# One decoder layer on one core: denominators of cross attention in quarters, quotients inside self-attention, a rewritten last stage

## The chip, the cores and the metric

The kernel runs on one core of a Trainium2 chip, as one program. The metric is device time in microseconds. TensorE (PE) multiplies matrices into PSUM, VectorE (DVE), ScalarE (ACT) and GpSimd (POOL) work on tiles of 128 partitions, and SyncE (SP) issues all of the DMA transfers named here, in the order of its program. Engines wait for each other by semaphores only.

## The reference, cut to what matters

```python
x = x + self_attention(layernorm(x))                       # x: 2 x 1024 x 512
x = x + cross_attention(layernorm(x), ctx, ctx, mask)      # ctx: 2 x 2048 x 512, mask: 2 x 1024 x 2048
x = x + ffn(layernorm(x))

# self_attention: 16 heads of 64; q and k of each head divided by their norm and scaled
attn = softmax(einsum('bhid,bhjd->bhij', q, k) * 64 ** -0.5); out = (attn @ v) @ Wo + bo
# cross_attention: 16 heads of 32, no bias
attn = where(mask == 0, -1e9, einsum('bhqd,bhkd->bhqk', q / 32 ** 0.5, k)); out = (softmax(attn) @ v) @ w_o.T
# ffn: 64 units s, each with 16 hidden numbers
s = x @ Win + bin; h = relu(s[..., None] * W1 + b1); g = einsum('btmh,mh->btm', h, W2) + b2; out = g @ Wout + bout
```

Softmax is computed here without subtracting the maximum: exponentials, their product with the values, and their sums (the denominators) are formed apart, and divided at some later place.

## The kernel before, in words

Five stages follow each other, with a barrier between them; activations go through DRAM scratch from one to the next.

**Self-attention** (`self_attention`): layer norm, then 16 units u, a pair of heads in one batch each. In a unit TensorE projects q, k, v (three products of F32R parts: high x high, low x high, high x low; "F32R" is a type of reduced width, a fp32 number is kept as a high and a low part), makes scores for 8 key tiles j, multiplies the exponentials (`probs`) with the values into `o_ps`, and at the end multiplies the sums of the exponentials (`pacc`, which VectorE adds up) with a matrix of ones (L472): that gives the denominators in `m_ps`, a bank that the next projection overwrites (L418). ScalarE copies `o_ps` to `o_sb` (L549) and the denominators to `den_sb` (L555), and SP stores both. Projection of unit u + 1 runs inside unit u.

**Context projections** (`context_projections`): K and V of the context for cross attention, 4 chunks of 512 tokens of each batch. ScalarE casts to the high parts (`c_whi`, `c_hi`), VectorE subtracts to get the low ones (`c_wlo`, `c_lo`, L1173 to L1183). VectorE also takes the minimum of 32 tiles of the mask (512 KB each), and at the start inverts the self-attention's denominators (L1178), which SP stores as 1/denominator. K goes to DRAM as fp32.

**Output projection "b"** (`output_projection`): 4 chunks of 512 tokens. The attention's output is loaded in 2 halves (`boraw`, 1 MB), 1/denominator is broadcast over partitions by DMA (`brbc`, 16 x 512 KB), VectorE or GpSimd multiplies them (L1551), ScalarE makes the high part (L1802), VectorE the low one (L1663), TensorE projects (L1858 to L1860), VectorE adds the residual and does the layer norm, TensorE transposes, and projects cross attention's queries (`bz_ps`, stored as fp32 `bq`).

**Cross attention** (`cross_attention`): 8 groups `it` (4 heads in one batch), each 32 steps s: 2 halves f of the queries (512 each) x 16 key tiles j. A step on TensorE is `scores` (4 fp32 products of 32 rows, into slots `sc_ps` of 2 heads; 3 slots) and `values` of the step before; on ScalarE two exponentials of 128 x 1024 (L1408); on VectorE two additions into `acc` (L1434), in 13 of 16 steps, two of which, j = 7 and 13, TensorE sums instead (L1362) by products with ones. At a half's end TensorE multiplies `acc` by ones (L1369), VectorE copies output and denominators, and SP stores both.

**Last stage "e"**: `output_projection` again, with the cross attention's output, its own denominators (loaded, inverted, stored, broadcast), w_o, residual, layer norm and the feed-forward network: units (`ez_ps`), 8 relus on ScalarE from `essb` (L1826) that VectorE gathers with weights (`egsb`, L1723, L1727), and the last product (L1927).

`exact_attention` runs only if a flag asks for it, for which the data of this case gives no reason.

## Time and profile before

| what | value |
|---|---|
| median of 3 runs | 2074.2 us (2070.83 to 2078.05) |
| the profiled execution | 2076.75 us, of which its span is 2075.0 |
| granted TensorE clock, mean of the span | 0.953 |
| busy in the span | PE 1842.4, DVE 1263.2, ACT 1097.1, POOL 205.3 us |
| DMA | 145.59 MB |
| stages, us from the span's start | layer norm to 38, self-attention to 836, context to 1060, projection b to 1240 and its drain to 1272, cross attention to 1901, last stage to 2075 |

A span begins with the first instruction and ends with the last one. In the lines below, a name as `d_sc<-d_q,d_k` is the output and the inputs of an instruction, L1342 its line in the kernel, and what stands in brackets is how long the engine was idle before it, and what released it. An execution's time is its span and 1.75 us around it.

### The profile page before, as it was taken

The page shows a single profiled execution, that of the slowest core. Times are in us where ns is not written, and L with a number is a line of the kernel's source. Part 1 is how long each engine was busy: PE and PEld are TensorE (multiplying, and loading weights), DVE is VectorE, ACT ScalarE, POOL GpSimd, SP SyncE. Part 2 cuts the span into 40 slices and gives each one's busy share as a digit, 9 for nine tenths or more (in the row PEclk, how much of TensorE's full clock was granted, in tenths as well). Part 3 has the DMA queues.
Part 4 walks back from the last instruction along what each step waited for, and adds up shares of the span by engine and source line. Part 5 has one row for each costly group of instructions (what it writes and reads, how often), then busy time and mean ns, then how long its engine had stood idle before and what let it go on. Part 6 is the DMA issues. An engine that isn't in the chain of part 4 may idle for free. (4 is left out here: it accounts for less than half of the span.)

```text
span 2075.0 us, 31315 instructions
## 1 busy us (share of the span) xinstructions
PE 1842.4 (89%) x10816; PEld 1013.9 (49%) x10816; DVE 1263.2 (61%) x1484; ACT 1097.1 (53%) x1379; POOL 205.3 (10%) x115
## 2 busy tenths in 40 slices
PE   5799999999999999599937887999999999996754
PEld 4666666666666664377736673222222222221632
DVE  6355555555555556344426644887877878875685
ACT  2355555555555556343311224877877878874222
POOL 1111111111111110000005310000000000000421
PEclk9899999999999999799969998999999999998977
DMA  3000000000000000566799713011011011001621
GB/s 112 1 26 11 27 10 25 10 25 20 25 16 20 25 11 12 194 218 222 244 232 205 180 66 138 7 62 57 6 62 57 6 62 57 6 11 43 174 65 56
DMA packets 91827, 145.59 MB, mean 70 GB/s; under 512 B 9040, under 2 KB 55120, under 8 KB 89680
## 3 DMA queue, kind: packets, MB, share of 16 engines
q1 hardware_dynamic: 91728, 144.23, 22.9%
q8 instruction: 67, 1.10, 0.2%
q14 instruction: 32, 0.26, 0.0%
HBM read 101.74 MB, written 42.47 MB: 70 GB/s over the span
## 5 line engine op out<-in xcount | busy, mean ns | idle before, releaser
L1408 ACT ACTIVATE d_p<-d_sc 128x1024 f32<-128x1024 f32 x512 | 496.4, 1022 | 138.5 <-PE d_sc L1342 126.6
L1434 DVE TENSOR_TENSOR d_acc<-d_acc,d_p 128x1024 f32<-128x1024 f32 x384 | 443.3, 1220 | 86.8 <-ACT d_p L1408 86.7
L1342 PE MATMUL d_sc<-d_q,d_k 32*128 32x512 f32 x2048 | 332.7, 647 | 21.7 <-ACT d_p L1408 8.4
L543 ACT ACTIVATE probs<-sc_ps 128x1024 f32<-128x1024 f32 x256 | 248.3, 1022 | 93.7 <-PE sc_ps L445 80.4
L1354 PE MATMUL d_ops<-d_p,d_v 128*32 128x512 f32 x2048 | 274.2, 608 | 1.2 <-ACT d_p L1408 1.2
L645 DVE TENSOR_TENSOR pacc<-pacc,probs 128x1024 f32<-128x1024 f32 x192 | 226.4, 1221 | 41.6 <-ACT probs L543 41.6
L456 PE MATMUL o_ps<-probs,qkv 128*64 128x512 f32 x1024 | 247.7, 605 | 0.0
L1342 PEld LDWEIGHTS d_sc<-d_q,d_k 32*128 32x128 f32 x2048 | 113.5, 184 | 242.9 <-ACT d_p L1408 125.7
L609 DVE TENSOR_REDUCE ss<-sq 128x8 f32<-128x512 f32 x64 | 43.9, 686 | 252.3 <-ACT qkv L527 252.3
L418 PE MATMUL m_ps<-w_hi,xnT_hi 128*128 128x384 f32 x512 | 181.3, 354 | 12.9 <-DVE klo L630 8.4
L420 PE MATMUL m_ps<-w_hi,xnT_lo 128*128 128x384 f32 x512 | 174.7, 341 | 0.0
L419 PE MATMUL m_ps<-w_lo,xnT_hi 128*128 128x384 f32 x512 | 174.4, 341 | 0.0
L526 ACT ACTIVATE sq<-m_ps 128x256 f32<-128x256 f32 x128 | 49.2, 385 | 229.4 <-PE m_ps L420 229.4
L391 POOL TENSOR_TENSOR nrm<-ss,half 128x8 f32<-128x8 f32 x64 | 104.9, 1639 | 648.4 <-DVE ss L609 648.4
L1354 PEld LDWEIGHTS d_ops<-d_p,d_v 128*32 128x32 f32 x2048 | 40.4, 108 | 197.7 <-ACT d_p L1408 162.2
L418 PEld LDWEIGHTS m_ps<-w_hi,xnT_hi 128*128 128x128 f32 x512 | 98.5, 192 | 56.0 <-issue 42.4
L456 PEld LDWEIGHTS o_ps<-probs,qkv 128*64 128x64 f32 x1024 | 62.2, 136 | 118.0 <-issue 117.6
L445 PE MATMUL sc_ps<-qhi,khi 64*128 64x512 f32 x512 | 115.1, 445 | 0.4 <-ACT probs L543 0.4
L445 PE MATMUL sc_ps<-qhi,klo 64*128 64x512 f32 x512 | 101.5, 390 | 0.0
L445 PE MATMUL sc_ps<-qlo,khi 64*128 64x512 f32 x512 | 101.3, 390 | 0.0
L419 PEld LDWEIGHTS m_ps<-w_lo,xnT_hi 128*128 128x128 f32 x512 | 98.6, 193 | 0.0
L420 PEld LDWEIGHTS m_ps<-w_hi,xnT_lo 128*128 128x128 f32 x512 | 98.3, 192 | 0.0
(175 smaller groups left out, 2354.3 us busy)
## 6 DMA issues: line engine op xcount, KB each, us to landing
c_mask<-mask SPq DMA_DIRECT2D x34, 512.0 KB, 5.3
c_raw<-ctxT SPq DMA_DIRECT2D x10, 1024.0 KB, 7.6
attnT_dram<-o_sb SPq DMA_DIRECT2D x16, 512.0 KB, 2.7
k_dram<-c_k SPq DMA_DIRECT2D x32, 256.0 KB, 7.4
v_dram<-c_v SPq DMA_DIRECT2D x32, 256.0 KB, 4.7
boraw<-attnT_dram SPq DMA_DIRECT2D x8, 1024.0 KB, 18.7
brbc<-rsum_dram SPq DMA_DIRECT2D x16, 512.0 KB, 18.3
d_k<-k_dram SPq DMA_DIRECT2D x8, 1024.0 KB, 5.0
```

The lines of the kernel that those rows point to most:

```text
L391: pool.tensor_tensor(nrm[:, k % 2, :], ss[:, k % 2, :], half8[:], ALU.pow).then_inc(s_nrm, 1)
L418: pe.matmul(m[:, 0:W3], xnT_hi[:, c, tok], w_hi[:, c, :], start=(c == 0), stop=False)
L419: pe.matmul(m[:, 0:W3], xnT_hi[:, c, tok], w_lo[:, c, :], start=False, stop=False)
L420: last = pe.matmul(m[:, 0:W3], xnT_lo[:, c, tok], w_hi[:, c, :], start=False, stop=(c == DC - 1))
L445: last = pe.matmul(sc_ps[f][:, h * HALF:(h + 1) * HALF], k_st[par][own, keys], q_st[par][own, q], start=(c == 0), stop=(c == 2))
L456: last = pe.matmul(o_ps[64 * h:64 * h + 64, q], qkv[par][:, j, 2 * P + 64 * h:2 * P + 64 * h + 64], probs[j % 2][f][:, h * HALF:(h + 1) * ...
L543: act.activation(probs[j % 2][f][:], sc_ps[f][:], ACT.Exp, scale=DH ** -0.5).then_inc(s_pr, 1)
L645: dve.tensor_tensor(acc[:], acc[:], probs[j % 2][f][:], ALU.add).then_inc(s_acc, 1)
L1342: last = pe.matmul(sc_ps[q % NS][:, h * HALF:(h + 1) * HALF], k_sb[par][own, j * P:(j + 1) * P], q_sb[par][own, f * HALF:(f + 1) * HALF], ...
L1354: last = pe.matmul(o_ps[32 * h:32 * h + 32, :], v_sb[par][:, j, 32 * h:32 * h + 32], probs[s % NP][:, h * HALF:(h + 1) * HALF], start=(j = ...
L1408: act.activation(probs[s % NP][:, pair * 2 * HALF:(pair + 1) * 2 * HALF], sc_ps[q % NS][:], ACT.Exp, scale=DK ** -0.5).then_inc(s_pr, 1)
L1434: dve.tensor_tensor(acc[f][:, cols], acc[f][:, cols], probs[s % NP][:, cols], ALU.add).then_inc(s_acc, 1)
```

## The change

Self-attention: ScalarE's copy of the denominators goes, VectorE inverts them instead (`invert_sums`), behind the unit's other work. SP spreads the result: 4 row stores to DRAM, their landing, 2 loads that broadcast it over 64 partitions each (`r_bc`). VectorE multiplies `o_sb` by it in the next unit, before key tile 4 (`quotient`), and only then SP stores the output. VectorE also takes the mask's 32 minima, two in each unit, from one buffer, and before the last pair of units SP loads the first weights and context of the next stage (`load_first`, 2 MB).

```diff
+                def spread(u, p, b):
+
                     sp.wait_ge(s_dsb, u + 1)
...
+                            sp.dma_start(rsum1_dram[b, p, h:h + 1, f * HALF:(f + 1) * HALF],
+                                         rden_sb[r:r + 1, :]).then_inc(s_dst, 16)
+                    sp.wait_ge(s_dst, 64 * (u + 1))
...
+                        sp.dma_start(r_bc[64 * h:64 * h + 64, :],
+                                     rsum1_dram[b, p, h:h + 1, :].to_broadcast([64, N])).then_inc(s_rb, 16)
...
-                def collect_sums(u, first=False):
-                    act.wait_ge(s_den, u + 1)
...
-                    act.activation(den_sb[:], m_ps[0][:], ACT.Copy).then_inc(s_dsb, 1)
...
+                def invert_sums(u, first=False):
+                    dve.wait_ge(s_den, u + 1)
+                    if not first:
+                        dve.wait_ge(s_dst, 64 * u)
+                    dve.reciprocal(rden_sb[:], m_ps[0][:]).then_inc(s_dsb, 1)
...
+                            if j == 4 and not f0:
+                                quotient(u - 1)
+                            if j in (2, 7):
+                                mask_minimum(u, j // 4)
...
                         if not last:
                             squares(u + 2, 0)
+                        invert_sums(u, f0)
...
+                quotient(2 * PAIRS - 1)
```

Context projections: no minima and no inversion; K is stored as high and low parts (ScalarE `k_hi`, VectorE's subtraction for `k_lo`), and SP loads only the second weights and context. Projection b: no broadcast, no quotient; the queries too are stored as high and low parts (`low_queries` on VectorE), 2 x 16 stores.

Cross attention: keys and queries come as high and low F32R parts (4 MB of loads for a group instead of 2.5), and a step's scores are three rounds of four products. One wait stands ahead of them for both slots, and they run two steps ahead of the values instead of one. There are 8 `probs` buffers for 4. VectorE adds 128 x 2048 at once. The steps whose sums TensorE takes are j = 6 and 11; their products, and those of `acc`, are done in quarters of 128 columns, one quarter in a step. VectorE inverts the denominators and multiplies the output by them in the next half, after the addition of j = 3.

```diff
-                for pair in range(2):
-                    q = 2 * s + pair
...
-                        last = pe.matmul(sc_ps[q % NS][:, h * HALF:(h + 1) * HALF], k_sb[par][own, j * P:(j + 1) * P],
-                                         q_sb[par][own, f * HALF:(f + 1) * HALF], start=True, stop=True)
-                    last.then_inc(s_sc, 1)
...
+                r = group(par, s, 1)
+                if r >= NS:
+                    pe.wait_ge(s_pr, exps_done(i, r - NS))
...
+                for c, (k, q) in enumerate(((k_hi, q_hi), (k_hi, q_lo), (k_lo, q_hi))):
+                    for h in range(4):
+                        own = slice(h * DK, (h + 1) * DK)
+                        slot = sc_ps[group(par, s, h // 2) % NS]
+                        last = pe.matmul(slot[:, (h % 2) * HALF:(h % 2 + 1) * HALF], k[par][own, j * P:(j + 1) * P],
+                                         q[par][own, f * HALF:(f + 1) * HALF], start=(c == 0), stop=(c == 2))
+                last.then_inc(s_sc, 1)
...
-                dve.tensor_copy(den_sb[f][:], den_ps[:]).then_inc(s_dsb, 1)
...
+                dve.reciprocal(den_sb[f][:], den_ps[:]).then_inc(s_dsb, 1)
+                dve.wait_ge(s_osb, NH * it + f + 3)
+                dve.wait_ge(s_dsb, NH * it + f + 3)
+                dve.tensor_tensor(o_sb[f][:], o_sb[f][:], den_sb[f][:], ALU.mult).then_inc(s_quot, 1)
```

Last stage: a function of its own, `feed_forward`, with loads two chunks deep, no denominators, relus that read the units from PSUM (the bias folded into a shift), the output's bias added by TensorE, and this order on VectorE and TensorE:

```diff
+            for n in range(CHUNKS):
+                residual(n, 0)
+                if n + 1 < CHUNKS:
+                    low(n + 1, 0)
+                residual(n, 1)
+                if n >= 2:
+                    for t in range(TC):
+                        result(n - 2, t)
+                if n + 1 < CHUNKS:
+                    low(n + 1, 1)
+                if n >= 1:
+                    low_transposed(n - 1)
+                residual(n, 2)
+                if n >= 1:
+                    for j in range(4):
+                        gather(n - 1, j)
+                residual(n, 3)
+                variance(n)
+                if n >= 1:
+                    for j in range(4, HH):
+                        gather(n - 1, j)
+                normalise(n)
...
+            for n in range(CHUNKS):
+                project(n, 0)
+                project(n, 1)
+                if n >= 2:
+                    outputs(n - 2)
+                if n >= 1:
+                    transpose(n - 1)
+                project(n, 2)
+                if n >= 1:
+                    units(n - 1)
+                project(n, 3)
```

VectorE at the end of the second unit of self-attention, before (L609 is the squares' sum for the unit after the next, L642 the first addition of the next unit):

```order
L645 TENSOR_TENSOR pacc<-pacc,probs 128x1024 x2
L609 TENSOR_REDUCE ss<-sq 128x8
L642 TENSOR_TENSOR pacc<-probs 128x1024 x2
L614 TENSOR_SCALAR nmax<-nrm 128x8
L616 RECIPROCAL rn<-nmax 128x8
```

and now:

```order
L673 TENSOR_TENSOR pacc<-pacc,probs 128x1024 x2
L637 TENSOR_REDUCE ss<-sq 128x8
L679 RECIPROCAL rden_sb<-m_ps 128x512
L670 TENSOR_TENSOR pacc<-probs 128x1024 x2
L642 TENSOR_SCALAR nmax<-nrm 128x8
L644 RECIPROCAL rn<-nmax 128x8
```

The inversion of the denominators (L679) has come between the squares and the next unit's first addition.

TensorE in cross attention, before, in steps around one whose sums it takes:

```order
L1342 MATMUL d_sc<-d_q,d_k 128x512 x2
L1354 MATMUL d_ops<-d_p,d_v 32x512 x4
L1362 MATMUL d_dps<-d_p,ones 32x512 x4
L1342 MATMUL d_sc<-d_q,d_k 128x512 x2
L1336 REGISTER_ALU
L1342 MATMUL d_sc<-d_q,d_k 128x512 x2
```

and now, in two neighbouring steps:

```order
L1374 MATMUL d_sc<-d_qhi,d_khi 128x512 x4
L1374 MATMUL d_sc<-d_qlo,d_khi 128x512 x4
L1374 MATMUL d_sc<-d_qhi,d_klo 128x512 x4
L1387 MATMUL d_ops<-d_p,d_v 32x512 x4
L1395 MATMUL d_dps<-d_p,ones 32x128 x4
L1374 MATMUL d_sc<-d_qhi,d_khi 128x512 x4
L1374 MATMUL d_sc<-d_qlo,d_khi 128x512 x4
```

The scores stand as three rounds of four, and a quarter of a sum (`32x128`) behind the values in place of a whole one.

VectorE in cross attention, where a half's output and denominators are collected behind its last addition, before:

```order
L1440 COPY d_o<-d_ops 128x512
L1427 REGISTER_ALU
L1429 REGISTER_ALU
L1430 TENSOR_TENSOR d_acc<-d_p 128x1024
L1427 REGISTER_ALU
L1430 TENSOR_TENSOR d_acc<-d_p 128x1024
L1445 COPY d_den<-d_dps 128x512
```

and now:

```order
L1490 COPY d_o<-d_ops 128x512
L1482 TENSOR_TENSOR d_acc<-d_p 128x2048
L1485 TENSOR_TENSOR d_acc<-d_acc,d_p 128x2048 x2
L1494 RECIPROCAL d_den<-d_dps 128x512
L1497 TENSOR_TENSOR d_o<-d_o,d_den 128x512
L1485 TENSOR_TENSOR d_acc<-d_acc,d_p 128x2048 x10
```

The copy of the denominators has become an inversion and a product, three additions into the next half.

## Rows read from the trace of the kernel before

**Rows 1.** Busy time of each engine by stage; the last columns: granted clock, DMA share, GB/s.

```profile
38.00:836.00 798.00, 780.34 (x4480) 499.00 (x4480) 430.18 (x616) 423.14 (x622) 104.97 (x65) 0.99 0.06 19
...
1060.00:1240.00 180.00, 136.12 (x579) 110.89 (x580) 92.37 (x101) 36.34 (x43) 54.90 (x14) 0.86 0.72 158
...
1272.00:1901.00 629.00, 613.21 (x4480) 165.92 (x4476) 500.96 (x451) 496.41 (x512) 0.37 (x1) 0.99 0.11 39
1901.00:2075.00 174.00, 90.04 (x336) 62.08 (x336) 111.08 (x149) 41.17 (x57) 37.76 (x15) 0.79 0.35 100
```

**Rows 2.** Timeline of one step of cross attention: start, duration, engine, line.

```profile
1602.82 1.94 ACT L1408 ACTIVATE d_p<-d_sc 128x1024 f32<-128x1024 f32 x2 [0.32 <-PE d_sc L1342]
1603.69 1.33 PE L1342 MATMUL d_sc<-d_q,d_k 32*128 32x512 f32 x8
1604.96 0.64 PE L1354 MATMUL d_ops<-d_p,d_v 128*32 128x512 f32 x4
1605.02 1.02 ACT L1408 ACTIVATE d_p<-d_sc 128x1024 f32<-128x1024 f32 x1 [0.26 <-PE d_sc L1342]
```

**Rows 3.** Groups of instructions by form: count, busy us, mean ns, idle before.

```profile
L1434 DVE TENSOR_TENSOR d_acc<-d_acc,d_p 128x1024 f32<-128x1024 f32 x384 | 443.3, 1220 | 86.8 <-ACT d_p L1408 86.7
...
L1362 PE MATMUL d_dps<-d_p,ones 128*32 128x512 f32 x256 | 33.3, 592 | 0.0
...
L616 DVE RECIPROCAL rn<-nmax 128x8 f32<-128x8 f32 x64 | 13.0, 203 | 2.2
...
L1178 DVE RECIPROCAL c_rden<-c_den 128x256 f32<-128x256 f32 x1 | 1.8, 1753 | 1.4 <-DMA c_den<-sum_dram 1.4
```

**Rows 4.** Timeline of TensorE in self-attention, end of a tile's scores.

```profile
814.65 0.40 PE L445 MATMUL sc_ps<-qlo,khi 64*128 64x512 f32 x2
814.89 0.39 PE L445 MATMUL sc_ps<-qhi,klo 64*128 64x512 f32 x2
815.21 1.94 PE L456 MATMUL o_ps<-probs,qkv 128*64 128x512 f32 x8
```

**Rows 5.** Timeline of self-attention between two units.

```profile
471.52 0.69 DVE L609 TENSOR_REDUCE ss<-sq 128x8 f32<-128x512 f32 x1 [7.69 <-ACT qkv L527]
...
474.98 0.44 PE L418 MATMUL m_ps<-w_hi,xnT_hi 128*128 128x384 f32 x1
```

**Rows 6.** Timeline, start of the context projections.

```profile
844.63 0.42 SPq L1093 DMA_DIRECT2D c_wraw<-xwkvT  x1
...
849.78 1.91 ACT L1136 ACTIVATE c_whi<-c_wraw 128x2048 fp32r<-128x2048 f32 x1 [15.42 <-DMA c_wraw<-xwkvT]
...
857.25 0.79 PE L1211 MATMUL c_ps<-c_hi,c_whi 128*128 128x512 f32 x1 [23.56 <-DVE c_lo L1176]
```

**Rows 7.** Timeline, start of output projection b.

```profile
1056.48 0.40 SPq L1574 DMA_DIRECT2D boraw<-attnT_dram  x1
...
1080.15 0.77 PE L1858 MATMUL bo_ps<-wo_xwq_hi,bohi 128*128 128x512 f32 x1 [30.68 <-DVE bolo L1663]
```

**Rows 8.** Timeline, inside output projection b.

```profile
1106.54 4.49 POOL L1551 TENSOR_TENSOR boraw<-boraw,brbc 128x2048 f32<-128x2048 f32 x1 [10.00 <-DMA boraw<-attnT_dram]
...
1115.40 0.77 PE L1858 MATMUL bo_ps<-wo_xwq_hi,bohi 128*128 128x512 f32 x1 [10.43 <-issue]
...
1150.63 0.52 PE L1898 MATMUL bt_ps<-bqsq,ones_block 128*128 128x512 f32 x1 [3.54 <-ACT bqsq L1819]
...
1197.94 0.80 PE L1898 MATMUL bt_ps<-bqsq,ones_block 128*128 128x512 f32 x1 [9.76 <-ACT bqsq L1819]
```

**Rows 9.** Timeline, first scores of cross attention.

```profile
1271.60 2.09 PE L1342 MATMUL d_sc<-d_q,d_k 32*128 32x512 f32 x8 [7.87 <-DMA d_q<-q_dram]
```

**Rows 10.** Timeline, start of the last stage.

```profile
1909.06 0.69 SPq L1574 DMA_DIRECT2D eoraw<-attn2T_dram  x1
...
1924.52 0.76 PE L1858 MATMUL eo_ps<-xwo_hi,eohi 128*128 128x512 f32 x1 [23.75 <-DVE eolo L1663]
```

**Rows 11.** Timeline, TensorE in the last stage.

```profile
1986.97 2.05 PE L1927 MATMUL ez_ps<-ffn_wout,egsb 128*128 128x512 f32 x2 [15.75 <-issue]
```

1125 lines of the change are left out of this document (608 added, 517 removed).

## Prediction

> **What bounds the kernel now.** I first cut the span into its stages and read the busy time of each engine in them [rows 1]. In self-attention TensorE is busy 780 of 798 us, VectorE 430: only work added to TensorE, or something that makes TensorE wait, costs there. In the two projection stages (180 and 174 us) TensorE is busy 136 and 90 us, and VectorE 92 and 111. In cross attention TensorE shows 613 of 629 us, but ScalarE and VectorE 496 and 501: three engines close together, so I read one step in the timeline [rows 2]. It is a loop, not a plain TensorE limit: ScalarE does two exponentials of 0.92 us pitch, then stands idle 0.26 to 0.32 us for the next scores, and starts again 2.20 us after the last start; TensorE spends 1.27 us on a step's scores (1603.69 to 1604.96) and some 0.99 on its values. 629.2 us over 8 groups of 2 halves of 16 steps is 39.3 us a half, 2.46 a step; the excess over 2.2 sits in steps that also sum denominators on TensorE (four more products of the form in [rows 3], 128 x 512). Last I read the waits of TensorE at the stage boundaries: 23.6, 30.7, 7.9 and 23.8 us [rows 6, 7, 9, 10], and inside the projections 10.4, 9.8 and 15.8 us [rows 8, 11]. So some 130 us of TensorE idle lie outside the two attentions, and that is where reordering can win.
>
> **An unknown price: the reciprocal of 128 x 512.** One of 8 elements takes 203 ns, one of 256 takes 1753 ns [rows 3], a slope of 6.25 ns an element, so 512 would be 3.35 us. Lower bound: 0.69 us, what a plain pass over 512 elements takes (the squares' reduce, [rows 5]). Upper: twice the row of 256, 3.5. I take 3.35, since the two rows are of the same instruction. The Trainium skill ("VectorE: DVE Perf Modes", "First, the fixed hardware budget" and "Specifications") says that the reciprocal is an iterative divide with a repeat count of 8 on an engine of 0.96 GHz; an estimate worked out from that page is 512 x 8 / 0.96 = 4.3 us, and the sum below would be about 28 us worse by it. The slope of the rows is 6 cycles rather than 8, so the rows speak against the full figure.
>
> **Self-attention loop: +11.** The unit's denominators are no longer copied by ScalarE (0.6 us) but inverted by VectorE, behind the squares. In one unit the squares end at 472.21 and TensorE's next projection, which overwrites that bank, starts at 474.98 [rows 5]. Squares' end + 0.07 + 3.35 = 475.63, and 0.13 for the release, is 0.78 us late. 14 of 16 units have such a successor: +11; with a cheap reciprocal 0. The other VectorE work (two mask minima of 1.2 us, a product of 1.2 us, 2.4 us of sums delayed) fits in 368 us of idle, so nothing; if that cover were gone, 16 x 3.6 = 58 us.
>
> **Self-attention end: +10, next stage's start: -6.** The last unit's chain is now reciprocal (3.35 for 0.6), four row stores and their landing (1.4 more than now on the path), two broadcasts (3), the product (1.3), the store of 512 KB (2.7, hidden before beside the sums): +9.9 to the end. But the 2 MB of the next stage are already there. Now the first load is issued at 844.63 [rows 6] and the first product comes at 857.25, 12.6 us later; without the load (5.1) and the wait for the second one (1.0) the same two casts and two subtractions take 6.7. -6. In the stage itself TensorE bounds; it loses the minima (VectorE) and gains subtractions (16 a batch, 0.69 each) and doubled K stores: 0.
>
> **Output projection b: -29.** Now the attention's output is loaded at 1056.48, the broadcast denominators queue behind and beside it, and TensorE starts at 1080.15 [rows 7]. Without broadcasts and quotients: loaded by about 1063 (5.1 us for 1 MB, the landing of the same size in [rows 6], and some for the rest of the queue), cast 1.9, subtraction 2.3: TensorE at 1068.8, -11.4. Its 10.4 us at 1115.40 is a chain of GpSimd's quotient of 4.5 us ahead of cast and subtraction [rows 8]; without it, 4.3 remain: -6. The 9.8 at 1197.94 and its smaller sister at 1150.6 (3.5) come from casts that queue behind GpSimd's quotients; I leave 2 each: -9. The rest, -2.6, is DMA traffic of 8 MB that goes. Bounds: -20 if residual and layer norm hold the pipeline anyway, -35 if all of them go.
>
> **b to cross: +5.7.** One subtraction more before the last store (1.5 with its wait), and 3 MB to load instead of 1.5 ahead of the first score: TensorE waits 7.9 us now [rows 9]; 1.5 MB more at the rate of [rows 6]'s load (1 MB in 5 us beside others; 1.5 MB some 4.2 alone) is +4.2.
>
> **Cross attention loop: -48.** Four fp32 products become twelve F32R ones in three rounds of four. In self-attention, two F32R products of 512 columns side by side follow each other at 0.235 us, and the last is followed by values after 0.32 [rows 4]. If four of 32 rows run side by side as two of 64 do, the scores take 0.235 x 2 + 0.32 = 0.79, and I take 0.885 with one more issue gap: 0.38 less than now. The wait is one for both slots, released by the first exponential of the step before: period = 1.02 (exponential) + 0.05 + 0.96 + 0.12 = 2.15. TensorE itself: 0.885 + 0.995 + a quarter of the denominators in 12 of 16 steps. A quarter is not in the trace; four whole ones cost 0.59 busy [rows 3], so it is between 0.15 and 0.59, and I take 0.3, nearer to a quarter since it has a quarter of the columns: 2.18. VectorE per half: 13 sums of 2048 elements at 2.33 (twice the row of 1220 ns, less one fixed part), copy 0.69, reciprocal 3.35, product 0.8: 35.2, and the next values wait about 1 us where the reciprocal comes late. So 36.3 a half, 581 us, -48. Bounds: cheap reciprocal 34.9 a half (-70); quarters of 0.45, 37.0 (-37).
>
> **Cross to last stage.** +6: reciprocal and product instead of a copy (+3.4), a bigger store (+0.6), VectorE about 2 us behind. The next start loses sum load, reciprocal, store, broadcast and quotient: output loaded at 1909.06, landed about 1912.8, cast 1.06, subtraction 1.23, TensorE at 1916 instead of 1924.52 [rows 10]: -9.
>
> **Last stage: -17.** From TensorE's start to the end 150.5 us now. VectorE's 111 us [rows 1] become its limit: per chunk four residuals of 1.57, 2 x 1.25, 4 x 0.62, eight gathers (9.9), four normalisations of 0.54, four results of 0.69 and waits make 29.4, four chunks and the tail 129 to 130. TensorE's wait of 15.8 [rows 11] goes. -21, of which I give back 4, since TensorE idles between bursts and its clock in this stage is 0.79 on average [rows 1].
>
> **Sum.** 11 + 9.9 - 6 - 29 + 5.7 - 48 + 6 - 9 - 17 = -76.4. The profiled execution took 2076.75 (span 2075.0), which makes 2000.3; the median is 2.55 below that execution: 1998.
>
> **Rivals.** (a) As above: chance 0.53, 1975 to 2022.
> (b) The reciprocal is as cheap as a plain pass: self-attention loses nothing (-11), both tails 2.7 less, cross -22: 1960. For it: only that wide instructions may be priced otherwise; against: two rows of the same instruction. 0.1.
> (c) The rounds of four pack worse, or the quarters cost 0.45 and more: at 0.13 us a step more in the loop, 256 steps, +33, less 5 that VectorE hides: 2010 to 2035. For it: no row of the trace has F32R on 32 rows. 0.2. The Trainium skill ("TensorE: Matmul & The Clock Gate", "Measured speedup vs the span model") gives 3.07 times, not 4, for four row tiles of K = 32; by an estimate from it a round would be 0.235 x 4 / 3.07 = 0.31, 0.07 more, which leads to about 2020. No run shows it yet.
> (d) Scores aren't the limit: the loop stays at 2.46, since one wait for both slots gives back what the rounds save. Then -76 + 48 = -28: 2046. Against it: ScalarE's idle names TensorE's scores as releaser [rows 2]. 0.07.
> (e) Slower: the 32-row products run only two abreast, so six pairs of 0.235: scores 1.51, TensorE a step 1.51 + 0.995 + 0.3 = 2.81, a half 45, cross 720: -76 + 48 + 91 = +63, 2137. It decides from 2.57 us a step up, where cross costs 28 more than now. For it: only pairs are seen with F32R. Against: today's fp32 scores need two records of 0.43 for each of four heads; two abreast that would be 1.7 and the row shows 1.27. 0.06. The last 0.04 is a self-attention in which masks or quotients hold the loop by more than 5 us a unit.
>
> **Numbers.** About 0.3% tells this kernel from itself. Range 1958 to 2035: it holds (a), (b) and (c). Faster 0.92, same 0.02, slower 0.06.
>
> **What would show it.** Right: RECIPROCAL of 128 x 512 near 3.35 us; a gap of about 0.8 us of TensorE behind each unit; rounds of scores 0.24 apart and exponentials 2.15 to 2.25 apart; no DMA wait of over 8 us at the second and last boundary; the cross stage near 585 us, self-attention near 847. Wrong: scores of over 1.1 us, TensorE waiting for VectorE's sums, or a half clock in the last stage.

## The result: 1992.9 us, and the profile after

The changed kernel took 1992.86 us (median of 4 runs, 1986.58 to 1995.13) against 2076.12 for the kernel before (4 runs, 2070.83 to 2079.73): ratio 0.9595, 95% interval 0.9569 to 0.9622, 83 us less. The forecast was 1998. The profiled execution is the fastest of the four, 1986.58 us, with a span of 1984.8; it is 90.2 us shorter than the span of before, where the forecast's sum was 76.4. So by traces the change gained 14 us more than forecast, and the median of 1992.9 lands 5 us from the forecast's 1998 partly because the other three runs were 6 to 9 us slower than the profiled one.

From the page of the changed kernel, busy time by engine:

```profile
PE 1774.6 (89%) x13008; PEld 1066.5 (54%) x13008; DVE 1360.0 (69%) x1364; ACT 1087.9 (55%) x1365; POOL 145.4 (7%) x102
```

Busy time by stage of the changed kernel (columns as in [rows 1]): self-attention, projection b, cross attention, last stage.

```profile
40.00:844.00 804.00, 779.13 (x4480) 496.03 (x4478) 527.77 (x677) 414.10 (x606) 104.94 (x64) 0.99 0.16 51
...
1082.00:1249.00 167.00, 151.50 (x656) 122.30 (x655) 84.90 (x124) 41.22 (x56) 26.59 (x8) 0.95 0.41 139
1260.00:1846.00 586.00, 547.12 (x6656) 219.40 (x6656) 545.03 (x254) 497.16 (x512) 0.00 (x0) 0.99 0.17 61
1865.00:1985.00 120.00, 92.48 (x352) 66.70 (x352) 85.12 (x143) 39.02 (x58) 5.41 (x4) 0.88 0.28 95
```

TensorE's first product of the context stage, of projection b, of cross attention and of the last stage, with its wait in brackets (the timeline of the changed kernel), as in [rows 6, 7, 9, 10]:

```profile
872.86 0.79 PE L1244 MATMUL c_ps<-c_hi,c_whi 128*128 128x512 f32 x1 [28.48 <-DVE c_lo L1210]
...
1081.58 0.76 PE L1764 MATMUL bo_ps<-wo_xwq_hi,bohi 128*128 128x512 f32 x1 [16.23 <-DVE bolo L1636]
...
1260.37 0.80 PE L1374 MATMUL d_sc<-d_qhi,d_khi 32*128 32x512 f32 x4 [11.56 <-DMA d_qlo<-q_dram]
...
1865.47 0.77 PE L2075 MATMUL e_ops<-xwo_hi,e_ohi 128*128 128x512 f32 x1 [19.36 <-DVE e_olo L1930]
```

The waits were 23.6, 30.7, 7.9 and 23.8 us and are 28.5, 16.2, 11.6 and 19.4. Set against the forecast, from the timelines of both kernels (TensorE's last and first products of the stages):

| stretch | forecast, us | measured, us |
|---|---|---|
| self-attention to TensorE's last product (833.7 to 844.4) | +11 | +10.7 |
| its end and the next start (wait 23.6 to 28.5) | +9.9 - 6 | +4.9 |
| context stage (192.2 to 192.5) | 0 | +0.3 |
| projection b: wait 30.7 to 16.2, stage 183.6 to 167.2 | -29 | -30.8 |
| b to cross (7.9 to 11.6) | +5.7 | +3.7 |
| cross attention (629.2 to 585.7) | -48 | -43.4 |
| cross to last stage (23.8 to 19.4) | +6 - 9 | -4.4 |
| last stage (150.5 to 119.3) | -17 | -31.2 |

All but the last row are within 5 us. The last row's stage runs from TensorE's first product to the end of the span. Groups of instructions of the changed kernel that the sum rested on:

```profile
L1460 ACT ACTIVATE d_p<-d_sc 128x1024 f32<-128x1024 f32 x512 | 497.2, 1023 | 95.2 <-PE d_sc L1374 91.5 <-DVE d_acc L1485 3.6
L1485 DVE TENSOR_TENSOR d_acc<-d_acc,d_p 128x2048 f32<-128x2048 f32 x192 | 440.0, 2292 | 14.2 <-ACT d_p L1460 5.4
L1387 PE MATMUL d_ops<-d_p,d_v 128*32 128x512 f32 x2048 | 273.6, 606 | 12.1 <-DVE d_o L1490 12.1
...
L1494 DVE RECIPROCAL d_den<-d_dps 128x512 f32<-128x512 f32 x16 | 53.7, 3358 | 16.5 <-PE d_dps L1395 16.5
L679 DVE RECIPROCAL rden_sb<-m_ps 128x512 f32<-128x512 f32 x16 | 53.6, 3350 | 4.8 <-PE m_ps L507 4.8
...
L1395 PE MATMUL d_dps<-d_p,ones 128*32 128x128 f32 x1024 | 51.4, 273 | 0.0
...
L1976 DVE SCALAR_TENSOR_TENSOR e_gsb<-e_relu,ffn_small,e_gsb 128x512 f32<-128x512 f32 x28 | 21.1, 752 | 3.1 <-DVE e_gsb L1976 0.5
```

An inversion of 128 x 512 takes 3.35 us, to the digit of the forecast. A gather of the last stage (L1976; VectorE multiplies a relu's output by a weight and adds it to the sum so far) takes 752 ns, while its mean before was 1334 (L1727, 28 of them, in both kernels): 16 us of VectorE's time that the forecast hadn't seen.

One unit's end in self-attention (timeline of VectorE and TensorE, changed kernel), as in [rows 5]:

```profile
475.08 0.69 DVE L637 TENSOR_REDUCE ss<-sq 128x8 f32<-128x512 f32 x1 [7.70 <-ACT qkv L562]
475.68 3.35 DVE L679 RECIPROCAL rden_sb<-m_ps 128x512 f32<-128x512 f32 x1
...
479.18 0.41 PE L453 MATMUL m_ps<-w_hi,xnT_hi 128*128 128x384 f32 x1 [0.58 <-DVE rden_sb L679]
```

The projection waits 0.58 us for the inversion; the forecast said 0.8. 14 units have such a wait, 8.0 us in sum.

Two steps of cross attention (timeline of TensorE and ScalarE, changed kernel), as in [rows 2]:

```profile
1605.74 0.51 PE L1374 MATMUL d_sc<-d_qhi,d_khi 32*128 32x512 f32 x4 [0.20 <-ACT d_p L1460]
1606.08 0.40 PE L1374 MATMUL d_sc<-d_qlo,d_khi 32*128 32x512 f32 x4
1606.31 0.40 PE L1374 MATMUL d_sc<-d_qhi,d_klo 32*128 32x512 f32 x4
1606.64 1.06 PE L1387 MATMUL d_ops<-d_p,d_v 128*32 128x512 f32 x8
1606.84 1.94 ACT L1460 ACTIVATE d_p<-d_sc 128x1024 f32<-128x1024 f32 x2 [0.24 <-PE d_sc L1374]
1607.52 0.40 PE L1395 MATMUL d_dps<-d_p,ones 128*32 128x128 f32 x8
1607.92 0.50 PE L1374 MATMUL d_sc<-d_qhi,d_khi 32*128 32x512 f32 x4
1608.96 1.02 ACT L1460 ACTIVATE d_p<-d_sc 128x1024 f32<-128x1024 f32 x1 [0.17 <-PE d_sc L1374]
```

Three rounds take 0.90 us (1605.74 to 1606.64), the rounds being 0.23 apart behind the first; a quarter of a sum takes 0.40 until the next scores begin. These two steps' exponentials start 2.12 us apart, those of nearly all other steps 2.18. Between the starts of the first exponentials of 16 steps, one half in the middle of the stage, lie (worked out from the timelines; five of the sixteen halves of the kernel before take 37.9 us, most others 39.2 or more):

```
before           2.91 2.06 2.39 2.07 2.37 2.09 2.36 2.10 3.22 2.07 2.41 2.05 2.41 2.07 3.25 2.07   37.9
changed          2.18 2.18 3.14 2.18 2.18 2.18 2.18 2.18 2.10 2.20 2.17 2.18 2.18 2.18 2.18 2.18   35.8
```

Before, three steps with whole sums stick out by 0.7 to 1.0 us, and the mean half has 39.0 by these starts; now in most halves one does, by 0.96. In every fourth half of the changed kernel one step takes 3.6 to 3.8, where the next iteration of the loop begins: mean 36.1 a half. The stage's 43.4 us are less than 16 times this difference, because the changed kernel's end is longer: from the last step's first exponential to TensorE's last product it takes 8.7 us, before 4.6.

### The profile page after: what moved, and what is told of

Its sections match the earlier page's. It is cut to its first block and busy times, and to the rows that moved or that the text cites. A ratio compares the mean times of both kernels' runs of the same rounds, so it can differ in the third digit from the quotient of the medians.

```text
span 1984.8 us, 34358 instructions
## 1 busy us (share of the span) xinstructions
PE 1774.6 (89%) x13008; PEld 1066.5 (54%) x13008; DVE 1360.0 (69%) x1364; ACT 1087.9 (55%) x1365; POOL 145.4 (7%) x102
## 5 line engine op out<-in xcount | busy, mean ns | idle before, releaser
L1485 DVE TENSOR_TENSOR d_acc<-d_acc,d_p 128x2048 f32<-128x2048 f32 x192 | 440.0, 2292 | 14.2 <-ACT d_p L1460 5.4
L1387 PE MATMUL d_ops<-d_p,d_v 128*32 128x512 f32 x2048 | 273.6, 606 | 12.1 <-DVE d_o L1490 12.1
L1374 PE MATMUL d_sc<-d_qhi,d_khi 32*128 32x512 f32 x1024 | 130.2, 498 | 34.3 <-ACT d_p L1460 22.4
L1374 PEld LDWEIGHTS d_sc<-d_qhi,d_khi 32*128 32x128 f32 x1024 | 49.4, 182 | 144.5 <-ACT d_p L1460 130.4
L1374 PE MATMUL d_sc<-d_qhi,d_klo 32*128 32x512 f32 x1024 | 104.1, 393 | 0.0
L1374 PE MATMUL d_sc<-d_qlo,d_khi 32*128 32x512 f32 x1024 | 103.9, 393 | 0.0
```

What stands on the lines that cost most here:

```text
L1374: last = pe.matmul(slot[:, (h % 2) * HALF:(h % 2 + 1) * HALF], k[par][own, j * P:(j + 1) * P], q[par][own, f * HALF:(f + 1) * HALF], start ...
L1387: last = pe.matmul(o_ps[32 * h:32 * h + 32, :], v_sb[par][:, j, 32 * h:32 * h + 32], probs[s % NP][:, h * HALF:(h + 1) * HALF], start=(j = ...
L1485: dve.tensor_tensor(acc[f][:], acc[f][:], probs[s % NP][:], ALU.add).then_inc(s_acc, 1)
```

## Experiments

The ratios are to the kernel before, run beside each set on the same chip: medians 2077.83 us for e1 to e4, 2077.10 for e5 to e8, 2077.71 for e9 and e10.

### e1: the bank is freed by a copy

ScalarE's part is called behind its copies of the next projections, as in the kernel before; projection waits for it, and VectorE inverts in place.

```diff
+                def collect_sums(u, first=False):
+                    act.wait_ge(s_den, u + 1)
...
+                    act.activation(rden_sb[:], m_ps[0][:], ACT.Copy).then_inc(s_dcp, 1)
...
-                            pe.wait_ge(s_dsb, v - 1)
+                            pe.wait_ge(s_dcp, v - 1)
...
-                    dve.reciprocal(rden_sb[:], m_ps[0][:]).then_inc(s_dsb, 1)
+                    dve.reciprocal(rden_sb[:], rden_sb[:]).then_inc(s_dsb, 1)
```

> The changed kernel with one edit in self-attention: ScalarE copies the denominators out of PSUM (0.6 us, as before the change) and VectorE inverts the copy in place. Theory: the 10.7 us by which self-attention became longer are mostly the wait of TensorE's projection for VectorE's inversion of the PSUM bank, 0.58 us in 14 units in the trace. Then those gaps vanish, the stage to TensorE's last product is 8 us shorter (from 844.4 to about 836), the tail between the stages 0.6 us longer, and the kernel 7 to 8 us faster than the changed one: about 1985. Rival: VectorE's 3.35 us behind the squares delay its next additions and the low parts that TensorE also waits for (0.2 us a unit), or the mask and quotient work costs the time: then the stage stays within 3 us of 844.

Measured: 1987.15 us (1982.79 to 1991.84), ratio 0.9559 (0.9532 to 0.9585), with projection b 7 us longer in its trace than in the changed kernel's (e6 tells why). TensorE's last product of self-attention ends at 837.0 instead of 844.4, and its group of first products no longer names the inversion:

```profile
L454 PE MATMUL m_ps<-w_hi,xnT_hi 128*128 128x384 f32 x512 | 181.0, 354 | 13.0 <-DVE klo L666 8.5 <-PEq L187 4.5
```

So 7.4 of the 10.7 us were the wait for the inversion. Of the 3.3 that stay, the record shows where most are. In the last unit (timeline of e1; the changed kernel has the same) VectorE waits 5.8 us for a tile of the mask, ScalarE's exponentials wait for VectorE's additions behind it, and TensorE waits for them:

```profile
818.72 1.22 DVE L694 TENSOR_REDUCE mask_min<-mask_sb 128x1 f32<-128x1024 uint32 x1 [5.77 <-DMA mask_sb<-mask]
822.27 0.50 PE L481 MATMUL sc_ps<-qhi,khi 64*128 64x512 f32 x2 [1.75 <-ACT probs L579]
```

That is 1.9 us of TensorE's time with a second wait of 0.2, and the last sums' product waits 1.0 for VectorE. In the changed kernel VectorE's wait for the mask is 6.0 us in the last unit (SP issues the load at 821.26, behind the stores and loads that spread the denominators) and 2.3 to 3.1 us in earlier pairs of units. In the other units TensorE's waits are those of the kernel before, so there mask, quotient and additions cost nothing, as forecast.

### e2 and e7: GpSimd beside VectorE

e2 adds useless work to the changed kernel, e7 takes work from the kernel before (so its output lacks the feed-forward's output bias):

```diff
+                pool.wait_ge(s_xn, TC * (n + 1))
+                pool.wait_ge(s_idle, n + 2)
+                pool.tensor_tensor(idle_b[:], idle_b[:], idle_a[:], ALU.add).then_inc(s_idle, 1)
```

That was e2, in `feed_forward`; e7, in the stage "e" of the kernel before:

```diff
-                    pool.tensor_tensor(y[:, n % NY], y[:, n % NY], bout_bc[:].unsqueeze(1).to_broadcast([P, TC, D]),
-                                       ALU.add).then_inc(s_yb, 1)
+                    pool.nop().then_inc(s_yb, 1)
```

> The changed kernel with work added that nothing needs: in each chunk of the last stage GpSimd adds two tiles of 128 x 2048 in SBUF once the chunk is normalised, as the kernel before did for the output's bias (4.6 us each there). Theory: the gather on VectorE fell from 1334 to 752 ns because GpSimd is idle now; one that is issued while GpSimd works ends only with it, as the kernel before shows (4.9 us beside an addition of 4.7). Then the mean gather rises to about 1.0 to 1.3 us, single ones to over 4 us, and the stage of 119 us becomes 10 to 16 us longer: 2003 to 2009. Rival: the gather is faster for its new operands and place (relus from PSUM, interleaved order): then it stays at 0.75 and the stage within 2 us.

> The kernel before the change, without GpSimd's addition of the output's bias in the last stage (left out entirely, 4 times 4.7 us), all else as it was. Theory: gathers on VectorE that are issued beside it end with it (4.9 us instead of 0.75), so without it the last three groups of gathers fall from 10 us to 5.9, the mean of a gather from 1334 to about 0.95 us (two that meet the quotients stay long), and the stage of 150.5 us becomes 8 to 13 us shorter: 2062 to 2068. Rival: the long gathers have another cause, or TensorE's work hides them: within 3 us of the kernel before.

The timeline of the kernel before, at its seven gathers of one chunk, VectorE and GpSimd:

```profile
1967.42 14.01 DVE L1727 SCALAR_TENSOR_TENSOR egsb<-erelu,ffn_small,egsb 128x512 f32<-128x512 f32 x7
1967.03 4.74 POOL L1655 TENSOR_TENSOR ey<-ey,ffn_bout 128x2048 f32<-128x2048 f32 x1 [2.12 <-DVE exn L1695]
1972.37 2.34 POOL L1551 TENSOR_TENSOR eoraw<-eoraw,erbc 128x1024 f32<-128x1024 f32 x1 [0.60 <-DMA eoraw<-attn2T_dram]
1975.74 2.57 POOL L1551 TENSOR_TENSOR eoraw<-eoraw,erbc 128x1024 f32<-128x1024 f32 x1 [1.03 <-DMA eoraw<-attn2T_dram]
```

Seven gathers take 14.0 us while GpSimd does three additions or products. In e7 the group is:

```profile
L1726 DVE SCALAR_TENSOR_TENSOR egsb<-erelu,ffn_small,egsb 128x512 f32<-128x512 f32 x28 | 21.0, 751 | 2.9
```

e7 measured 2056.18 us against 2077.10, ratio 0.9892 (0.9874 to 0.9911): 21 us, more than expected. In its trace the last stage is 18.5 us shorter (150.5 to 132.0 us), projection b 3.5 longer (one more subtraction held up, see e6); every gather is at 0.75, those that met the quotients too, since the quotients now came later than they (in the same chunk the next one starts at 1975.96, when the last gather had begun). In e2 (1996.75 us, 1992.41 to 2010.32, ratio 0.9630, 0.9588 to 0.9672) the gathers stayed at 752 ns, against what was expected, and the time stayed below the expected 2003 to 2009: in the new order no gather stands beside the addition. Another instruction did (timeline of e2, VectorE and GpSimd):

```profile
1883.76 4.61 POOL L1931 TENSOR_TENSOR e_idleb<-e_idleb,e_idlea 128x2048 f32<-128x2048 f32 x1 [2.03 <-DVE e_xn L1965]
1883.77 0.69 DVE L1950 TENSOR_TENSOR e_y<-e_ops,e_res 128x512 f32<-128x512 f32 x1
1884.50 0.69 DVE L1952 BATCH_NORM_STATS2 e_stats<-e_y 128x6 f32<-128x512 f32 x1
1885.23 0.18 DVE L1954 BATCH_NORM_AGGREGATE e_mv<-e_stats 128x2 f32<-128x6 f32 x1
1885.33 4.13 DVE L1939 TENSOR_TENSOR e_olo<-e_oraw,e_ohi 128x1024 fp32r<-128x1024 f32 x1
```

The subtraction that makes low parts takes 4.13 us instead of 1.2: it ends 1.1 us after GpSimd's addition, as if it had started with the addition's end. A second one takes 4.03 in the next chunk. The residual (PSUM and SBUF), the statistics and the aggregation, in the same 4.6 us, take what they always take. The stage grew from 119.3 to 127.3 us. So it isn't the gather as such: other instructions of VectorE are held up too, here one with two inputs in SBUF.

Two inputs aren't the condition, though. Projection b shows VectorE instructions with one tensor input held in the same way: the variance's TENSOR_SCALAR of 128 x 4 (0.17 us elsewhere) beside GpSimd's quotient that starts at 1106.54 in the kernel before, and, in the changed kernel, the first of the four normalisations (0.53 us elsewhere, four in 1.91 in e6), which starts at 1112.29 and takes 4.80 beside the bias addition from 1112.25 on:

```profile
1106.69 4.37 DVE L1688 TENSOR_SCALAR bvar<-bmv 128x4 f32<-128x4 f32 x1
```

```profile
1111.83 6.17 DVE L1662 TENSOR_SCALAR bxn<-by,bmv,brstd 128x512 f32<-128x512 f32 x4
```

So all that are held read and write only SBUF, with one tensor input or two. That alone isn't enough: statistics and aggregation do so as well and aren't held.

The Trainium skill ("SBUF — State Buffer", "SBUF: two separate sides") has this rule: VectorE and GpSimd share a pair of ports as an exclusive lock. A VectorE instruction in a two-port mode takes it, and one with two SBUF inputs does against a GpSimd instruction that reads SBUF; the one that starts first holds the pair to its end, and the other is blocked. For instructions with two SBUF inputs the traces agree, with 4.9, 4.13 and (e10) 6.6 us; in which mode the TENSOR_SCALARs of 4.37 and 4.80 us ran, no trace here tells.

### e3: no inversion in cross attention

```diff
-                dve.reciprocal(den_sb[f][:], den_ps[:]).then_inc(s_dsb, 1)
+                dve.tensor_copy(den_sb[f][:], den_ps[:]).then_inc(s_dsb, 1)
```

> The changed kernel with the inversion of cross attention's denominators replaced by a copy of the same tile (0.69 us for 3.36; the output is multiplied by the denominators instead of divided). Theory: ScalarE's loop (2.177 us), TensorE (2.185) and VectorE (35.0 us a half, 2.19 a step) are level, a half takes 36.4 because VectorE arrives late at the copy of the output, for which TensorE waits 1.0 us a half. With 2.7 us a half less VectorE arrives in time, and the half falls to 35.0 to 35.4: 16 to 22 us faster than the changed kernel, 1972 to 1977. Rival 1, VectorE alone is the bound: 43 us, 1950. Rival 2, TensorE and ScalarE alone are: at most 3 us.

Measured: 1976.53 us (1974.65 to 1981.21), ratio 0.9509 (0.9493 to 0.9526), although projection b took 13 us more than in the changed kernel's trace (e6 tells why). Cross attention: 573.7 us from TensorE's first to last product instead of 585.7, the steps 2.18 but for the loop's next iterations (3.5) and one of 5.2 in the ninth half, no wait for the output's copy. The kernel's time is in the expected range, the stage's -12 is less than the theory's 16 to 22, and both rivals (43 and at most 3) are out. 2.7 us less work a half gave 0.75: VectorE's idle time in the middle of the stage grew from 1.8 to 3.8 us a half, so the loop of 2.18 us is the next limit close behind.

### e4: whole sums

```diff
-                                     source[:, h * HALF + k * QUARTER:h * HALF + (k + 1) * QUARTER],
+                                     source[:, h * HALF:(h + 1) * HALF],
```

(the call comes once, at k = 0.)

> The changed kernel with the denominators' products undivided: three times a half four products of 512 columns stand in one step, instead of quarters of 128 columns in 12 of 16 steps. Theory: a quarter occupies TensorE for 0.40 us (1.6 for four), a whole one for 0.7, so TensorE has 2.7 us a half less to do, but a step with a whole one takes 1.78 + 0.70 = 2.48 us against a loop of 2.18 that never catches up: 0.9 us a half more, less 0.1 for the other steps: 10 to 14 us slower than the changed kernel, 2003 to 2007. Rival, VectorE is the bound and its buffers take up the burst: no change within 4 us, or a gain where the sums come sooner.

Measured: 1996.30 us (1995.37 to 2007.60), ratio 0.9626 (0.9593 to 0.9658); span 1993.6 against 1984.8, and projection b the same 167.1 us. Cross attention took 597.5 us, +11.8, as expected of the stage; the kernel's 1996.3 is below the expected 2003 to 2007, which was counted from the changed kernel's median. Against that median e4 is only 3.4 us slower, by the spans of the traces 8.8. One step with a whole sum in the timeline of e4:

```profile
1599.81 1.06 PE L1387 MATMUL d_ops<-d_p,d_v 128*32 128x512 f32 x8
1600.69 1.04 PE L1395 MATMUL d_dps<-d_acc,ones 128*32 128x512 f32 x8
1601.67 0.51 PE L1374 MATMUL d_sc<-d_qhi,d_khi 32*128 32x512 f32 x4
1602.77 1.94 ACT L1457 ACTIVATE d_p<-d_sc 128x1024 f32<-128x1024 f32 x2 [0.81 <-PE d_sc L1374]
1604.95 1.94 ACT L1457 ACTIVATE d_p<-d_sc 128x1024 f32<-128x1024 f32 x2 [0.24 <-PE d_sc L1374]
```

A whole sum takes 0.98 us until the next scores (0.7 was expected), and ScalarE idles 0.81 instead of 0.24. Three such steps of 2.7 a half replace the one of 3.1: quarters take more of TensorE (1.6 us for 0.98) and yet less time, as TensorE has 0.4 us to spare in each step and no step has 1.

### e5: two rounds of scores

```diff
-                for c, (k, q) in enumerate(((k_hi, q_hi), (k_hi, q_lo), (k_lo, q_hi))):
+                for c, (k, q) in enumerate(((k_hi, q_hi), (k_hi, q_lo))):
...
-                                         q[par][own, f * HALF:(f + 1) * HALF], start=(c == 0), stop=(c == 2))
+                                         q[par][own, f * HALF:(f + 1) * HALF], start=(c == 0), stop=(c == 1))
```

> The changed kernel without the third round of cross attention's scores (low keys x high queries is left out, so the scores are less exact). In the changed kernel nearly all steps take 2.18 us, one a half takes 3.1 because VectorE copies the output late. Theory: 2.18 is the loop exponential, scores, exponential; a round less takes it and TensorE to 1.95 us a step, and then VectorE's 35.0 us of work a half is the bound: a half falls from 36.4 to 35.0 to 35.4, the stage from 584 to about 565. Rival 1, VectorE isn't near its limit: 1.95 a step, 32 us a half, stage 515 to 520. Rival 2, the third round doesn't count in the loop: stage unchanged within 3 us.

Measured: 1996.91 us (2 runs, 1992.75 and 2001.07), ratio 0.9613 (0.9587 to 0.9639); cross attention 592.8 us against 585.7: nothing gained, 7 us lost. The loop did go to 1.95 us a step, as the first sentence of the theory has it, but in 12 of the 16 halves one step grew to between 6.1 and 8.2 us, mostly 7.5, from mostly 3.1: a half 36.4 on average (changed: 36.1). The waits (groups of e5), one of them in the timeline, and the stretch around it with its granted clock:

```profile
L1387 PE MATMUL d_ops<-d_p,d_v 128*32 128x512 f32 x2048 | 290.1, 640 | 51.5 <-DVE d_o L1490 51.5
...
L1494 DVE RECIPROCAL d_den<-d_dps 128x512 f32<-128x512 f32 x16 | 53.7, 3357 | 17.2 <-PE d_dps L1395 17.2
```

```profile
1821.83 1.94 PE L1387 MATMUL d_ops<-d_p,d_v 128*32 128x512 f32 x8 [4.07 <-DVE d_o L1490]
```

```profile
1821.00:1824.00 3.00, 2.17 (x16) 0.69 (x16) 2.96 (x4) 0.00 (x0) 0.00 (x0) 0.50 0.00 0
```

TensorE waits 4.07 us for VectorE's copy of the output, and the eight products behind it take 1.94 us instead of 1.07, at a granted clock of 0.50; over the stage it is 0.93 instead of 0.99. VectorE in turn waits 1.1 us a half for the sums (1.0 in the changed kernel), since these are TensorE's and stand behind that copy, and 0.9 for exponentials, which come late as TensorE does. Thus VectorE is nearly the bound, at 35.0 us of work and some 2 of waits a half, and TensorE and VectorE hold each other up: rival 1 is out, and the theory's 565 too. Two runs 8 us apart don't give the kernel's time closely; the stage's waits are what this rests on.

### e6 and e10: one wait, and the changed kernel again

e6 has one line more, for GpSimd in projection b; e10 is the changed kernel as it is.

```diff
                 pool.wait_ge(s_res, 16 * (n + 1))
+                pool.wait_ge(s_lo, 2 * (n + 1))
                 pool.tensor_tensor(res[:], res[:], bias_bc[:].unsqueeze(1).to_broadcast([P, TC, D]), ALU.add)\
                     .then_inc(s_resb, 1)
```

> The changed kernel with one wait more: in output projection b GpSimd's addition of the bias (128 x 2048, 4.6 us) starts only when VectorE has made the low parts of that chunk. In the traces so far the stage from TensorE's first to last product took 167 us in three runs, 174 in one and 180 in one; the longer ones have one and two subtractions of 6.6 us instead of 2.3, each issued 0.02 to 0.13 us after GpSimd's addition started. Theory: whichever of the two starts first keeps the other waiting. Then no subtraction takes over 2.4 us, the stage takes 167 in the trace, and the median comes to 1985 to 1989, with less spread between runs than 9 us. Rival: the longer stages have another cause (transfers) and the wait only delays the residual: stage 170 or more, median 1993 or above.

> The changed kernel itself, unedited, on the chip of this call. Theory: its time depends on whether GpSimd's addition in output projection b starts just before or after VectorE's subtraction; so the runs lie between 1984 and 1997, median 1988 to 1994, and the trace shows in that stage 167 us from TensorE's first product to its last, or 6 to 7 us more for each subtraction of 6.6 us. Rival: the spread has another place; then the stage takes 167 whatever the run's time.

e6: 1987.14 us (1984.91 to 1990.86), ratio 0.9572 (0.9556 to 0.9588), projection b 167.2 us, no subtraction above 2.3, and 6 us between its fastest and slowest run: all as the theory said. e10, the same text as the changed kernel: 2001.38 us (1996.54 to 2003.21), ratio 0.9634 (0.9608 to 0.9660), with the median 7 us above the expected range. Its projection b took 180.4 us from first to last product. Two timelines of the same place, e10 and then the changed kernel, VectorE's two subtractions (x2) and GpSimd's addition:

```profile
1139.69 8.84 DVE L1636 TENSOR_TENSOR bolo<-boraw,bohi 128x2048 fp32r<-128x2048 f32 x2
1141.78 4.60 POOL L1626 TENSOR_TENSOR bres<-bres,bbias 128x2048 f32<-128x2048 f32 x1 [3.97 <-DMA bres<-x]
...
1149.18 0.80 PE L1789 MATMUL bz_ps<-bxThi,wo_xwq_hi 128*128 128x512 f32 x1 [5.56 <-DVE bqlo L1680]
```

```profile
1141.45 4.48 DVE L1636 TENSOR_TENSOR bolo<-boraw,bohi 128x2048 fp32r<-128x2048 f32 x2
1143.76 6.65 POOL L1626 TENSOR_TENSOR bres<-bres,bbias 128x2048 f32<-128x2048 f32 x1 [4.19 <-DMA bres<-x]
```

In e10 the addition started 0.1 us before the second subtraction, which then took 6.6 us, and TensorE waited 5.6 us (at the same place 1.2 in the changed kernel's trace, where the addition started 0.1 us after the subtraction and took 6.6 us itself, which did not lengthen the stage). It happened in two chunks: 13 us. In the eight traces in which the addition is free to fall either way, no subtraction is held up in three (stage 167 us), one in two (174) and two in three (180). The two traced runs of the changed kernel, 1986.6 and 2003.2 us, differ by 16.6, of which 13 are this and 4 are the last stage (119.3 and 123.5 us, granted clock 0.88 and 0.85); for its other six runs there is no trace. What tips it, perhaps the landing of the residual's load, I didn't vary.

The kernel before has such subtractions too, at 1121.71 and 1196.78, of 5.84 and 5.79 us, where the addition started 0.9 us ahead: that time is gone from the changed kernel's fast case, and no run shows how much of projection b's gain it is.

### e8: a version

e1's copy, e6's wait, and in cross attention:

```diff
-        on_pe = [6, 11]
+        on_pe = [7, 12]
...
-                        if at < 4 and f == 1:
-                            sums_quarter(it, 0, at)
+                        if 1 <= at < 5 and f == 1:
+                            sums_quarter(it, 0, at - 1)
...
                     for j in on_dve:
+                        if j == JT - 1:
+                            collect(it, 0)
                         add(i, par, 0, j)
-                        if j == 3 and not (first and par == 0):
+                        if j == 4 and not (first and par == 0):
                             collect_sums(it - 1, 1)
-                    collect(it, 0)
```

(the quarters and the copy of the other half are moved in the same way.)

> The changed kernel with the copy by ScalarE in self-attention and GpSimd's wait in projection b, and a new order in cross attention: VectorE copies the output before its last addition of a half instead of after it, TensorE takes the sums' quarters in steps 1 to 4 and those of key tiles 7 and 12, VectorE inverts after j = 4. Theory: the copy comes 2.3 us earlier, so the one step of 3.1 us a half falls to 2.2 (up to -15), self-attention gives 7 to 8, projection b up to 5: 1966 to 1974. Rival: VectorE is at its limit over the half, and the wait only moves from the copy to the sums' quarter or to a buffer: cross attention stays within 4 us of 584, total 1979 to 1986.

Measured: 1971.53 us (1968.38 to 1973.88), ratio 0.9486 (0.9470 to 0.9501): 21 us below the changed kernel's median (12.8 by the traces' spans, as its profiled run had no subtraction held up), and the fastest of all with the reference's work in full. Self-attention gave 5.4 us, not 7 to 8 (to TensorE's last product at 839.0). Cross attention 577.5 us, -8: TensorE's wait for the copy went from 12.1 to 0.8 us over the stage, but about half of the halves keep one step of 2.5 to 2.7 us. Half of what was hoped for, more than the rival allows.

### e9: fp32 scores

```diff
-                for c, (k, q) in enumerate(((k_hi, q_hi), (k_hi, q_lo), (k_lo, q_hi))):
+                for c, (k, q) in enumerate(((k_hi, q_hi),)):
...
-                        last = pe.matmul(slot[:, (h % 2) * HALF:(h % 2 + 1) * HALF], k[par][own, j * P:(j + 1) * P],
-                                         q[par][own, f * HALF:(f + 1) * HALF], start=(c == 0), stop=(c == 2))
+                        last = pe.matmul(slot[:, (h % 2) * HALF:(h % 2 + 1) * HALF], words(k[par][own, j * P:(j + 1) * P]),
+                                         words(q[par][own, f * HALF:(f + 1) * HALF]), start=True, stop=True)
```

> The changed kernel with each step's three rounds of F32R products replaced by one round of four fp32 products of the same sizes (of the high parts read as fp32, so the scores are less exact), all waits, loads, quarters and orders as they are. The kernel before had steps of 2.06 and 2.39 us by turns with fp32, the changed one has 2.18: the question is what the rounds bring. Theory: the four fp32 products occupy TensorE 1.26 us as before (0.90 for the three rounds), and with one wait for both slots the loop becomes 1.02 + 0.05 + 1.30 + 0.12 = 2.5 us; a half 40.5, the stage about 650, the kernel 2050 to 2065. Rival: fed at once the four take 0.95 us, a step 2.23 and the kernel is at most 15 us slower than the changed one: then quarters and order alone made the gain.

Measured: 2034.31 us (2029.34 to 2035.99), ratio 0.9797 (0.9770 to 0.9825), 33 us above e10, which ran on the same chip with the same 180 us in projection b. Timeline of e9:

```profile
1600.33 1.14 PE L1374 MATMUL d_sc<-d_qhi,d_khi 32*128 32x512 f32 x8 [0.23 <-ACT d_p L1460]
1601.40 1.06 PE L1387 MATMUL d_ops<-d_p,d_v 128*32 128x512 f32 x8
1602.28 0.40 PE L1395 MATMUL d_dps<-d_p,ones 128*32 128x128 f32 x8
1602.70 1.14 PE L1374 MATMUL d_sc<-d_qhi,d_khi 32*128 32x512 f32 x8
```

Four fp32 products fed at once take 1.07 us (1600.33 to 1601.40), between what the two sides said; a step takes 2.37 and the stage 617.2 us. So within the new order the F32R rounds bring 0.19 us a step and 31 us of the stage. With fp32 in both, the new order as a whole is 12.0 us faster than the kernel before (617.2 against 629.2), which is also what e4 gives for the quarters. That the rest of the order (one wait, two steps ahead, eight buffers) brings nothing is not shown by that: no run varies it alone.

## Why the prediction was right

**Bound and loop.** That cross attention is a loop of exponential, scores, exponential was right: forecast 2.15, measured 2.18, and e5 moves it to 1.95 with one round less, e9 to 2.37 with fp32. "Three rounds in 0.885": 0.90. "A quarter between 0.15 and 0.59, I take 0.3": 0.40. 36.3 us a half, taken as the stage over 16: 36.6. This includes 4 us more at the stage's end (8.7 for 4.6), which the sum put at nothing. What I got wrong is where the 43 us come from: I set 2.2 of before against 2.18 and still credited the rounds with 0.38 us a step. Plain steps went only from 2.23 (2.06 and 2.39 by turns) to 2.18. In the new order e9 shows 0.19 for the rounds; that the two waits of the old order hid the rest is my reading, which no run shows.

**Reciprocal.** The slope of the two rows in [rows 3] gave 3.35 us, and both inversions measure 3.35 and 3.36. The 4.3 us estimated from the repeat count that the Trainium skill gives ("VectorE: DVE Perf Modes", "First, the fixed hardware budget") are not what this chip shows: 6.25 ns an element is 6 cycles of the 0.96 GHz in its "Specifications". Rival (b) is out.

**Self-attention +11, +10, -6.** +10.7, then +4.9 for the two; e1 shows 7.4 us of the first to be the wait named. That the rest made it +11 is luck: 0.58 us a unit instead of 0.78 is 3 less, and the mask's tile that lands late in the last unit, with what follows it, is 3 more, where the sum had nothing for the mask ("fits in 368 us of idle").

**Projection b -29.** -30.8. TensorE started 9.9 us after the load's issue, where I had 12.3; of this 1.6 is in no term, as a landing at 1063, 1.9 and 2.3 make 1067.2 and not 1068.8. The quotients' two waits shrank from 10.4 and 9.8 to 4.5 and 1.3, and new ones of 3.9 and 2.1 us for VectorE's `norm_q` stand near the end (1226.6 and 1247.8). What I didn't see is that GpSimd's remaining addition can give 6 or 13 of it back.

**b to cross.** +3.7 for +5.7. The loads took 3.8 us more (10.0 us from first issue to the last landing that the scores need, before 6.2), near the 4.2 of the sum; its 1.5 for one subtraction more didn't come, as the first load is issued 1.5 us after TensorE's last product in both kernels.

**The step that failed in size: the last stage, -17 for -31.2.** "Eight gathers (9.9)" took 1334 ns from a group's mean that [rows 3] doesn't even show, and that mean was a mixture: 0.75 us alone, which 23 of 28 took, up to 4.9 beside GpSimd for the other five. The change takes GpSimd's quotients and its bias addition out of this stage, so the gathers fall to 752 ns and the eight to 5.8 us a chunk, 16 us in the stage, more than the 14 by which the forecast missed. e7 gives 18.5 us in the kernel before by leaving out that addition alone; e2, by adding one, costs 8 us in the new order, through another instruction. The price of a kind of instruction that stayed the same changed, because its neighbour on another engine went. Whether VectorE's work is the stage's limit, as forecast, no run tests by itself: in its 119 us VectorE is busy 85 and TensorE 92.

**Rivals.** (c) is half true: the quarters cost 0.40, but the rounds pack without loss, so its 2010 didn't come. Its estimate of 2020 was also too low by its own working: 0.07 us more a round is 0.21 a step of three rounds, 54 us in 256 steps. By the Trainium skill's 3.07 for four row tiles ("TensorE: Matmul & The Clock Gate", "Measured speedup vs the span model") a round would have been 0.31; here four F32R products of 32 rows follow each other in 0.23, like two of 64 in [rows 4], and like one of 128 rows in projection b of the kernel before (0.23 from 1121.19 to 1121.42). (d) and (e) are out by the steps of 2.18 us.

## What to carry to other kernels

A group's mean with a wide spread is no price: before using it, look at single instructions, and at what GpSimd does in the same microseconds. If VectorE has TENSOR_TENSOR, SCALAR_TENSOR_TENSOR or TENSOR_SCALAR instructions on the critical path that read and write only SBUF, let GpSimd's wait for them, as e6 does with one line. And where three engines are level, spread a burst over the steps even if the sum of work grows (e4), but look for what is late next before work is taken from one of them: 0.23 us a step less on TensorE gave nothing (e5), as VectorE's copy was late already. And work that fits into an engine's idle time can still cost where its data comes late, as the mask's tile in the last unit of self-attention (e1).

## What the runs showed of the hardware that I had not expected

- VectorE's subtraction of 128 x 2048 takes 2.29 us, or 6.6 us when GpSimd's addition of 128 x 2048 began up to 0.15 us before it; the other way round GpSimd's takes 6.6 us instead of 4.6. Which one it is differs from run to run, and is worth 13 us of this kernel.
- VectorE's TENSOR_SCALAR on SBUF, with one tensor input, is held too: 4.37 us for 128 x 4 (0.17 elsewhere), 4.80 for 128 x 512 (0.53 elsewhere). Additions and subtractions with one input in PSUM (0.69 us), the statistics (0.69) and their aggregation (0.18) are not.
- Four fp32 products of 32 rows and 512 columns take 1.07 us fed at once (e9), 1.19 to 1.27 when fed as two pairs behind two waits ([rows 2] and the steps beside it).
- A new iteration of cross attention's loop costs 1.4 to 1.6 us once in four halves of the changed kernel. At the start of the ninth half it has a step of 3.7, and three of the traces (e3, e8, e10) one of 4.5 to 5.2 us, in which TensorE waited for nothing that the trace names; the kernel before has steps of 5.7 us there and 6.7 in its fifth half. I can't say what that is.
- In e5 a wait of TensorE of 4 us is followed by products at a granted clock of 0.50: eight of them in 1.94 us instead of 1.07. In cross attention's twelve steps of 6.1 to 8.2 us it fell to this level each time, and not in those of 3.9 and 4.4.
